# A vision tower on one core: four stages of the kernel rewritten together

**Trace summary.** The page is one execution under the profiler, slowest core; times in us unless marked ns, Lnnn a source line. Parts: engine busy times, 40 slices in busy tenths (PEclk is TensorE's granted clock), DMA queues, the critical chain, the costliest instruction groups (busy, mean ns, idle before and its releaser), DMA issues. The chain is left out here.

```text
span 3300.0 us, 40149 instructions
## 1 busy us (share of the span) xinstructions
PE 2909.6 (88%) x12437; PEld 2239.6 (68%) x12454; DVE 1855.9 (56%) x3823; ACT 977.8 (30%) x2527; POOL 860.4 (26%) x1371
## 2 busy tenths in 40 slices
PE   7959999996769999999999987899999999965555
PEld 5644555553658888888888876688888888853333
DVE  5847666663535555554554577534334345448887
ACT  1112222221223333332322321233333334424444
POOL 2555655653360000000000073522212122201221
PEclk9979999997589999999999998856556557758898
DMA  2130000000033323244545230000000000010000
GB/s 58 54 140 1 0 0 0 0 0 34 24 133 114 147 95 144 98 145 163 189 165 189 95 101 11 2 2 3 2 2 3 3 2 3 4 43 10 14 14 13
DMA packets 60001, 183.35 MB, mean 56 GB/s; under 512 B 8782, under 2 KB 47247, under 8 KB 53408
## 3 DMA queue, kind: packets, MB, share of 16 engines
q1 hardware_dynamic: 42784, 155.18, 13.0%
q0 software_dynamic: 6272, 16.85, 1.6%
q10 hardware_dynamic: 10880, 10.49, 0.9%
HBM read 148.85 MB, written 33.64 MB: 55 GB/s over the span
## 5 line engine op out<-in xcount | busy, mean ns | idle before, releaser
L1217 PE MATMUL ex_ps_up<-ex_xT,ex_wt 128*128 128x256 f32 x2560 | 573.0, 380 | 15.6 <-DMA ex_b<-experts_b_dram 15.6
L1217 PEld LDWEIGHTS ex_ps_up<-ex_xT,ex_wt 128*128 128x128 f32 x2560 | 481.4, 190 | 87.6 <-issue 21.9
L1189 POOL DMA_INDIRECT ex_routed<-ys_dram,place x66 | 66.5, 1007 | 939.9 <-DMA ys_dram<-ex_yrow 920.1
L1305 DVE SCALAR_TENSOR_TENSOR ex_gl<-ex_ps_up,ex_wt,ex_x 128x256 f32<-128x256 f32 x320 | 140.1, 479 | 266.2 <-ACT ex_x L1258 266.2
L577 PE MATMUL rec_ps_sk<-rec_T,rec_ident 128*128 128x256 f32 (+1 forms) x512 | 242.6, 647 | 12.9 <-DVE rec_T L710 12.9
L1693 POOL CAST at_pad<-qkv 128x64 fp32r (+1 forms) x512 | 105.1, 250 | 563.9 <-PE at_ps_n L1719 563.9
L1217 PE MATMUL ex_ps_up<-ex_xT,shared_w 128*128 128x256 f32 x1088 | 245.8, 383 | 3.9 <-DVE ex_glc L1309 3.3
L577 PE MATMUL rec_ps_sq<-rec_Tq,rec_ident 128*128 128x256 f32 (+1 forms) x512 | 244.1, 646 | 0.0
L1217 PEld LDWEIGHTS ex_ps_up<-ex_xT,shared_w 128*128 128x128 f32 x1088 | 207.6, 192 | 33.4 <-issue 4.4
L1258 ACT ACTIVATE ex_x<-ex_ps_up,ex_wt 128x256 f32<-128x256 f32 x320 | 134.4, 471 | 277.8 <-PE ex_ps_up L1217 277.8
L1833 DVE TENSOR_REDUCE at_mx<-at_ps_s 128x2 f32<-128x256 f32 x128 | 54.2, 424 | 271.0 <-PE at_ps_s L1743 270.9
(11 more groups left out here) (282 smaller groups left out, 5696.0 us busy)
## 6 DMA issues: line engine op xcount, KB each, us to landing
ex_wt<-experts_dram SPq DMA_DIRECT2D x40, 2568.0 KB, 8.9
xs_dram<-rec_zero_rows SPq DMA_DIRECT2D x10, 1024.0 KB, 12.1
ex_xrow<-xs_dram SPq DMA_DIRECT2D x40, 256.0 KB, 3.0
ys_dram<-ex_yrow ACTq DMA_DIRECT2D x40, 256.0 KB, 3.1
ex_b<-experts_b_dram SPq DMA_DIRECT2D x41, 128.0 KB, 3.2
tok_xa<-tok_x_dram SPq DMA_DIRECT2D x16, 260.0 KB
tok_xr<-tok_xr_dram SPq DMA_DIRECT2D x16, 256.0 KB, 2.7
out_dram<-ff_res SPq DMA_DIRECT2D x32, 128.0 KB, 1.7
```

Source lines behind the costliest of these rows:

```text
L1217: last = nc.tensor.matmul(ps_up[h % 2][:, w, k, :], w13[t.w][:, c, w, k, h * P:(h + 1) * P], xT[t.b][:, c, :], start=c == 0, stop=c == 1)
L1305: last = nc.vector.scalar_tensor_tensor(gl[:, k, :], ps_up[h % 2][:, 0, k, :], b13[t.w][:, h, 0, k:k + 1], x3[:, k, :], ALU.add, ALU.mult)
```

**Old kernel.**

| | us |
|---|---|
| median of 3 executions | 3280.63 (3276.67 to 3352.8) |
| the profiled execution, its own time | 3301.79 |
| its span | 3300.0 |
| TensorE busy | 2909.6 (88%) |
| VectorE busy | 1855.9 (56%) |
| ScalarE busy | 977.8 (30%) |
| GpSimd busy | 860.4 (26%) |
| recurrence, steady part | 224 to 760 |
| projection stage | 2000 to 2110 |
| attention, steady part | 2140 to 2940 |
| feed-forward: weight rounding, then tiles | 2942 to 2966, then to 3300 |

**Reference program.**

```python
# recurrence: 16 steps, 32 blocks of an 8x8 state for each row
k, v, q = (layernorm(x) @ W.T for W in (W_k, W_v, W_q))
def step(S, kvq):
    k_norm = k_t / (norm(k_t) + 1e-6)
    delta = v_t - einsum('bnij,bnj->bni', S, k_norm)
    S_new = tanh(S + einsum('bni,bnj->bnij', delta, k_norm))
    Sq = einsum('bnij,bnj->bni', S_new, q_t)
    return S_new, Sq * silu(Sq)
# attention: 16 heads of width 16, causal, 257 keys (class token and 256 tokens)
Q, K = rope(layernorm(x) @ W_Q.T), rope(layernorm(x) @ W_K.T)
x += softmax(causal(Q @ K.T / 4)) @ V @ W_O.T
# feed-forward with weights rounded to -1, 0, 1 and activations to 8 bits
wq = clip(round(w * s), -1, 1) / s          # s = 1 / mean(abs(w))
xq = clip(round(x * t), -128, 127) / t      # t = 127 / max(abs(x)) of a row
x += bitlinear(silu(bitlinear(x, w_gate)) * bitlinear(x, w_up), w_down)
```

**Modification.** Recurrence: the state and its products are laid out with j outermost; the first step skips the sum over a zero state; the rows are normalised by ScalarE with a scale and a shift that GpSimd computes; the gate needs two GpSimd operations instead of four.

Projection: rows normalised on ScalarE in the same way; the rounding of the feed-forward weights is moved here, between the first turns, and the rounded weights go through DRAM as BF16.

Attention: the class key becomes a key column beside the others; keys are copied by VectorE and queries by ScalarE; the value product is turned round, with the values as weights in zero-padded groups of 32 columns and the probabilities as moving data, so that the output comes transposed; denominators are transposed and applied once for each image; the order of the work is shifted across images.

Feed-forward: the prepared weights are loaded; the transposition of the attention output goes; two clips go; the projection of a later tile is added before the gate product, and the root comes before the last addition on GpSimd.

The diff, cut to its core:

```diff
 # recurrence
-        S = m.sb("S", [P, U, BW, BW])
+        S = m.sb("S", [P, BW, U, BW])
...
             def root(k):
                 rstd_steps.round(k)
                 pool.wait_ge(var_done, k + 1)
+                if not isinstance(k, int) or k > 0:
+                    pool.wait_ge(xn_done, k)
+                nc.gpsimd.tensor_tensor(shift[:, :], mv[:, :, 0], minus[:, :], ALU.mult)
                 rstd_steps.then_wait(nc.gpsimd.tensor_tensor(rstd[:, :], mv[:, :, 1], eps[:, :], ALU.add))
-                nc.gpsimd.tensor_tensor(rstd[:, :], rstd[:, :], mhalf[:, :], ALU.pow).then_inc(rstd_done, 1)
+                rstd_steps.then_wait(nc.gpsimd.tensor_tensor(rstd[:, :], rstd[:, :], mhalf[:, :], ALU.pow))
+                nc.gpsimd.tensor_tensor(shift[:, :], shift[:, :], rstd[:, :], ALU.mult).then_inc(rstd_done, 1)
...
-                out_steps.then_wait(nc.gpsimd.tensor_tensor(o[:, :, :], o[:, :, :], sqh[b][:, :, :], ALU.add))
-                out_steps.then_wait(nc.gpsimd.tensor_tensor(o[:, :, :], o[:, :, :], sq[b][:, :, :], ALU.mult))
...
-                    last = nc.tensor.matmul(out[:, 0:(hi - lo) * BW], ident[:, :], product[:, lo:hi, :, j],
+                    last = nc.tensor.matmul(out[:, 0:(hi - lo) * BW], ident[:, :],
+                                            product[:, j, lo:hi, :].rearrange("p u i -> p (u i)"),
                                             start=j == 0, stop=j == BW - 1)
...
+            def normalise(k, tiles):      # on ScalarE; in the projection stage likewise
+                if not isinstance(k, int) or k > 0:
+                    act.wait_ge(xT_done, k)
+                act.wait_ge(rstd_done, k + 1)
+                for s in range(2):
+                    last = nc.scalar.activation(xn[:, s, :], tiles(s), ACT.Identity, bias=shift[:, s:s + 1],
+                                                scale=rstd[:, s:s + 1])
+                last.then_inc(xn_done, 1)
...
-                steps.then_wait(nc.vector.tensor_tensor(t, over(delta[:, lo:hi], 3, BW), over(kn[b][:, lo:hi], 2, BW),
-                                                        ALU.mult))
+                steps.then_wait(nc.vector.tensor_tensor(t, over(delta[:, lo:hi], 1, BW), along_j(kn[b][:, lo:hi]), ALU.mult))
 # projection
+            def sum_parts():
+                for k in range(3):
+                    act.wait_ge(part_in[k], 16)
+                    last = nc.scalar.activation(wq[:, k, :], wf[:, k, :], ACT.Abs, accum_out=sums[:, k:k + 1])
+                last.then_inc(summed, 3)
...
-            all_turns(act, turn)
+            all_turns(act, turn, sum_parts, scale_parts, round_parts)
...
-            all_turns(dve, turn)
+            all_turns(dve, turn, invert_total, clip_parts)
 # attention
+                for hh in range(2):
+                    nc.tensor.matmul(ps_s[b][:, hh, 0:KC], q[hh][:, 1, :], k[hh][:, :], start=True, stop=False)
+                for hh in range(2):
+                    nc.tensor.matmul(ps_s[b][:, hh, KC:KC + 2 + P], q[hh][:, 0, :], k[hh][:, 0:2 + P],
                                      start=False, stop=False)
...
                 for hh in range(2):
-                    nc.tensor.matmul(ps_v[:, 0, h, :], p[:, hh, 0:P], v[0], start=True, stop=True)
-                    nc.tensor.matmul(ps_v[:, 1, h, :], p[:, hh, P:2 * P], v[0], start=True, stop=False)
-                    last = nc.tensor.matmul(ps_v[:, 1, h, :], p[:, hh, 2 * P:3 * P], v[1], start=False, stop=True)
+                    nc.tensor.matmul(to[hh], v[0][hh], p[:, hh, 0:2 * P], start=r in (0, 2), stop=False,
+                                     skip_group_check=True)
+                for hh in range(2):
+                    last = nc.tensor.matmul(to[hh][:, P:2 * P], v[1][hh], p[:, hh, 2 * P:3 * P],
+                                            start=False, stop=False, skip_group_check=True)
...
+            def copy_k(n, nb, r):
+                dve.wait_ge(q_copied, R * n + r + 2)
+                nc.vector.tensor_copy(kT[nb][:, r, 2:KC].rearrange("p (s t) -> p s t", s=2), ps_n[:, 1, :, :])\
+                    .then_inc(k_copied, 1)
 # feed-forward
+                sp.dma_start(wq[:, k, :, :], ternary[:, k, :].rearrange("p (c n) -> p c n", c=2)).then_inc(up_in, 16)
...
-                v.tensor_scalar(z[b][:, :], z[b][:, :], MAGIC - 128, MAGIC + 127, ALU.max, ALU.min)\
-                    .then_inc(zr_done, 1)
...
                 if exists(t + 1):
                     round_x(t + 1, 1 - b)
+                if exists(t + 2):
+                    add_projection(t + 2)
                 if exists(t):
                     multiply(t, b)
-                if exists(t + 2):
-                    add_projection(t + 2)
```

More of the change, by code:

```diff
@@ L1 @@
+import math
 from contextlib import ExitStack
@@ L459, in all_turns, with tiles_of @@
                 turn(n, n % 2)
+        def tiles_of(k):
+            if isinstance(k, int) and k == 0:
+                return lambda s: H[:, CLS + s, :]
+            return lambda s: H[:, bass.ds(2 * k - 2 + s, 1), :]
         block = stack.enter_context(nc.Block())
@@ L716, in change @@
                 steps = change_steps[g]
-                steps.round(n)
-                s, t = S[:, lo:hi], T[:, lo:hi]
-                dve.wait_ge(sk_done[g], n + 1)
+                if not isinstance(n, int) or n > 0:
+                    steps.round(n - 1)
+                s, t = S[:, :, lo:hi], T[:, :, lo:hi]
+                if isinstance(n, int) and n == 0:
+                    nc.vector.tensor_tensor(s, over(kvq[b][:, 1, lo:hi], 1, BW), along_j(kn[b][:, lo:hi]), ALU.mult)\
+                        .then_inc(pre_done[g], 1)
+                    return
+                dve.wait_ge(sk_done[g], n)
                 sk = ps_sk[g][:, 0:(hi - lo) * BW].rearrange("p (u j) -> p u j", j=BW)
                 steps.then_wait(nc.vector.tensor_tensor(delta[:, lo:hi], kvq[b][:, 1, lo:hi], sk, ALU.subtract))
-                steps.then_wait(nc.vector.tensor_tensor(t, over(delta[:, lo:hi], 3, BW), over(kn[b][:, lo:hi], 2, BW),
-                                                        ALU.mult))
+                steps.then_wait(nc.vector.tensor_tensor(t, over(delta[:, lo:hi], 1, BW), along_j(kn[b][:, lo:hi]), ALU.mult))
                 nc.vector.tensor_tensor(s, s, t, ALU.add).then_inc(pre_done[g], 1)
@@ L1404, in queries_keys_values, with by_pair @@
         keys_done = m.sem("keys_done")
+        cls_turned = m.sem("cls_turned")
         vcls_out = m.sem("vcls_out")
+        part_in = [m.sem(f"part_in{k}") for k in range(3)]
+        summed = m.sem("summed")
+        total_done = m.sem("total_done")
+        wscale_done = m.sem("wscale_done")
+        part_scaled = m.sem("part_scaled")
+        part_clipped = m.sem("part_clipped")
+        part_rounded = m.sem("part_rounded")
+        ternary_out = m.sem("ternary_out")
+        def by_pair(x):
+            return x.rearrange("p (q e t) j -> p q e t j", e=2, t=2)
         PAIRS = NT // 2
@@ L1410, in exists, with all_turns @@
             return not isinstance(k, int) or k <= last
-        def all_turns(engine, turn):
+        def all_turns(engine, turn, *extras):
             pairs = (PAIRS - 3) // 2
-            with engine.Fori(0, pairs) as i:
+            for k, extra in enumerate(extras):
+                turn(2 * k, 0)
+                turn(2 * k + 1, 1)
+                extra()
+            with engine.Fori(len(extras), pairs) as i:
                 turn(2 * i, 0)
@@ L1549, in moments @@
                 last.then_inc(var_done, 1)
[L1551 to L1557, removed]
-                last.then_inc(xp_done, 1)
             def rotate(k, b):
@@ L1641, in attention @@
         pv_done = m.sem("pv_done")
-        sc_less = m.sem("sc_less")
         pc_done = m.sem("pc_done")
+        vz_ready = m.sem("vz_ready")
+        prep_done = m.sem("prep_done")
+        acc_done = m.sem("acc_done")
+        rd_copied = m.sem("rd_copied")
         o_read = m.sem("o_read")
-        o_done = m.sem("o_done")
         def all_sequences(engine, sequence):
-            with engine.Fori(0, (NB - 2) // 2) as i:
+            sequence(0, 0)
+            sequence(1, 1)
+            with engine.Fori(1, NB // 2 - 1) as i:
                 sequence(2 * i, 0)
@@ L1715, in turn_qk @@
                 pe.wait_ge(padded, R * n + r + 1)
-                pe.wait_ge(qk_copied, R * n + r + 1)
+                pe.wait_ge(q_copied, R * n + r + 1)
+                pe.wait_ge(k_copied, R * n + r + 1)
+                if r == 1 and later(n, 2):
+                    pe.wait_ge(rd_copied, n - 1)
                 for a in range(2):
@@ L1760, in values @@
-            def values(n, r):
-                if r == 0:
+                pe.wait_ge(pT_copied, R * n + r + 1)
+                for hh in range(2):
+                    for c, col in enumerate((KC + 2, 2, 2 + P)):
+                        last = nc.tensor.transpose(ps_t[:, hh, c * P:(c + 1) * P],
```

(89 more changed lines are left out.)

506 lines of the change are left out of this document (257 added, 249 removed).

**Predicted.** Stages run one after the other, each saving up to what its next-slowest engine needs. Savings of 145, 265, 75 and 18 us less 5 lost, about 500 us, led to 2780 us, range 2660 to 2940.

**Effect.** Run time went down by 19.3%.

The kernel after takes 2651.61 us in the median of ten runs (2650.11 to 2654.58). Its ratio to the kernel before is 0.8069, with a 95% interval of 0.8049 to 0.8088. The kernel before scatters more: in its ten runs it took 3276.67 to 3363.88 us, 3328.61 in the median. The ratio counts only the fast ones of these, 3276.67 to 3306.16 us.

What follows compares the result with a forecast made beforehand.

Steps and rivals of the forecast that it cites:

- recurrence 145 us saved: Recurrence: with j outermost, TensorE needs about 21 us a step in place of 33, VectorE bounds it; 16 steps save 145 us.
- attention 265: Attention: a head pair takes 4.2 us in place of 6.25, over 128 pairs, saving 265 us.
- the feed-forward turns 75: Feed-forward: two clips go and earlier projection shortens the wait for the root; 2.2 us a turn, 75 us saved.
- its weight rounding 18: Feed-forward: the 24 us of weight rounding shrink to a load, saving 18 us.
- 5 lost in the projection: Projection: normalising on ScalarE gains little and the weight rounding now lies there, so 5 us are lost.
- That more streaming would raise the clock: Attention: the turned value product streams 256 and 128 columns, which should raise TensorE's clock from 0.58.
- with waits I put the pair at 4.2 us: Attention: a head pair, waits included, takes 4.2 us in place of 6.25; 265 us saved.
- Its estimate of TensorE, about 3 us a pair: Attention: with the value product turned, class matmuls gone and a higher clock, TensorE needs about 3 us a pair.
- VectorE was put at 3.2 us: Attention: VectorE, with the copy of the keys, needs 3.2 us a head pair.
- The allowance of 1.0 us for waits: Attention: waits lift a head pair from VectorE's 3.2 us to 4.2 us.
- Contiguous products were to cost 0.24 us a pass: Recurrence: passes adding up along j, once contiguous, cost what the projection's do, 0.238 us in place of 0.475.
- a step was to take 24.5 us: Recurrence: VectorE bounds the step with 22 us of work; with waits it takes 24.5 us.

**Why the prediction was right in sign and too small.**

The prediction gave 2780 us, with 2660 to 2940, against a time before of 3280.63. The measured 2651.61 lies 8 us under the range. It summed five terms: recurrence 145 us saved, attention 265, the feed-forward turns 75, its weight rounding 18, and 5 lost in the projection. The traces give 177, 390, 67, 23 and 5. Some of its products are rounded up: 33 less 24.5 us over 16 steps is 136 (144 with the 33.5 that 536 us over 16 give), 6.25 less 4.2 over 128 pairs 262, and 2.2 over 33 turns 73.

The main cause of the outcome is attention: 390 of the 651 us between the two spans. TensorE there was saturated at a granted clock of 0.58, busy 790 of 801 us, with VectorE and ScalarE waiting. Two edits carry most of it. With the value product alone turned round in the kernel before (constants standing in for the values), attention fell from 792 to 537 us and the clock rose to 0.84. With the score matmuls alone reordered, so that the two heads' passes stand side by side, it fell to 583 us at a clock of 0.73. Both together gave 478 us, 314 of the 388 us by which the stage from first to last exponential shrank. Each is a single execution, and the old stage itself, judged by the whole times, varies by about 90 us from one to another, so these gains are good to a few tens of us. The remaining 75 us came with the rest of the attention edit, and their cause stays open. There the longest wait for the maxima falls from 7.0 to 2.0 us, but that this wait is the 75 us was only argued. A second candidate is the class key: with both edits the clock still averaged 0.84 and fell behind each image's burst of 16 two-column class matmuls, which the new kernel no longer has; its clock is 0.99. In the new kernel, putting only the old value product back cost 92 us, with the clock still at 0.87: what turning the product is worth depends on what else holds the clock down.

That more streaming would raise the clock was right, and a run shows it apart from any saving of work. With every old value pass made eight times as wide, same loads and same order, the stage fell from 792 to 588 us and the clock rose from 0.58 to 0.86. The Trainium skill, in "TensorE: Matmul & The Clock Gate" (Part 1), says that the throttled state is the default and that activity releases it. The trace agrees, with the reading that a TensorE which the profile shows as 99% busy can still sit at the lower of the two levels, 1.2 GHz. Two stretches of the kernel before, 16 us at the upper level and then 197 at the lower:

```profile
core 0: us, PE busy (x) PEld busy (x) DVE busy (x) ACT busy (x) POOL busy (x), PEclk, DMA share, GB/s
...
2492.00:2508.00 16.00, 15.55 (x127) 14.11 (x126) 8.41 (x18) 8.10 (x32) 5.48 (x24) 1.00 0.00 0
2509.00:2706.00 197.00, 195.73 (x822) 171.74 (x823) 75.66 (x170) 64.58 (x256) 39.40 (x166) 0.50 0.01 3
```

The step that failed is "with waits I put the pair at 4.2 us". Its estimate of TensorE, about 3 us a pair, was close (363 us for 127 pairs, 2.86), in part by luck: it held nothing for the reordered scores, which take 0.62 us less a pair at full clock (1.28 and 0.66 us in the old kernel with turned values). VectorE was put at 3.2 us and measured 2.79 (354 us for 127). It took 2.63 before (334 us for 127), so the copies that came and the class operations that went, among them a maximum of 0.18 us a pair, added only 0.16 on balance. The allowance of 1.0 us for waits was 0.39. Together the pair took 3.18 us, 1.02 us less than forecast, and that is 130 us over the stage. The prediction also did not name the reordered scores, which are worth 208 us by themselves in the old kernel: of TensorE's work it named the value product and the class matmuls and left the scores as they were.

Recurrence: the mechanism and the size of a step were right. Contiguous products were to cost 0.24 us a pass and cost 0.23 to 0.265, VectorE was to become the bound and is busy 95% of the stretch, and a step was to take 24.5 us and takes 24.6, from 34.7. With only the layout put back the kernel took 2809.93 us, 158 more, and the stage 167 us more, of 177 gained. The Trainium skill, in "Advanced Engine Details and Errata" (SBUF Cachelines), says that SBUF reads lose speed when each access falls into another 16-byte cacheline; the products before lay 32 bytes apart, and the trace agrees, with 0.47 us against 0.23. The term was 32 us too small. The traces give 10.1 us for each of the 14 steps in between, 142 us. Some 17 us more come off at the start, where the first step now skips the product and the sum over a zero state, and another 17 behind the last addition to the state (49 us before, 32 after); neither was priced by itself.

Feed-forward: a turn went from 9.48 to 7.39 us, 2.09 where 2.2 was forecast. The preparation of the weights shrank by 23 us: the first statistics come 5.4 us after the start of the block where they came after 28.8. The projection's loss of 5 us was met; the stage as a whole gained nothing from normalising on ScalarE. How much of the loss is the weight rounding and how much the slower rows on ScalarE (0.59 us each, 0.41 on VectorE) was not tried.

**What to carry to other kernels.**

Read the granted clock of a stage before its busy share: here a TensorE saturated at a clock of 0.58 meant passes that were too narrow and too serial, and widening them alone paid 203 us, pairing the scores alone 208. Matmuls over few rows ran side by side here only when those on different rows of the array stood next to each other in the program. And edits that lifted the same limit did not add up: 255 and 208 us by themselves gave 314 together.

**What the runs showed of the hardware.**

More work in less time: eight times the streamed columns in the value passes made the stage 203 us shorter, by the clock, which rose from 0.58 to 0.86.

The clock fell behind bursts of very narrow matmuls. In the kernel before, each fall inside attention begins within 1 us of the start of an image's 16 two-column class matmuls, and the longest last 198 us. With the value passes widened it falls at every image too, but is back after 10 us. In the new kernel, without the bursts, it does not fall between 1976 and 2373 us. That the burst causes the fall was not tried by itself, and it is not the only cause: in the new kernel with the old value product put back, without bursts, the clock falls for short times as well and averages 0.87.

Two matmuls of 48 rows each, on rows 0 to 47 and 64 to 111, ran together when issued one after the other: 0.39 us for both passes of 258 columns, as long as one alone lasts (0.388 us in the mean of 256). In the kernel before with turned values the six score matmuls of a pair took 1.28 us ordered by head and 0.66 us ordered across heads. Not all of that is the sharing of the array: the two masks, which use all 128 rows, take 0.23 us together when they stand side by side and 0.22 us each when they do not, for a reason that stays open. The Trainium skill, in "TensorE: Matmul & The Clock Gate" (Part 3), describes matmuls on different row groups as running concurrently; the trace agrees for the pairs of 48 rows.

Two of GpSimd's small operations became slow when VectorE became the bound. The rows of GpSimd in the recurrence, from 300 to 550 us, first in the kernel after (VectorE busy 95% of the stage):

```profile
L522 POOL TENSOR_TENSOR rec_shift<-rec_shift,rec_rstd 128x2 f32<-128x2 f32 x11 | 20.4, 1859 | 0.9
L538 POOL COPY rec_ocls<-rec_o 32x8 f32 x10 | 20.2, 2023 | 1.7 <-POOL H L536 1.7
```

and with only the layout put back (VectorE busy 66%):

```profile
L522 POOL TENSOR_TENSOR rec_shift<-rec_shift,rec_rstd 128x2 f32<-128x2 f32 x7 | 1.4, 197 | 0.5
...
L538 POOL COPY rec_ocls<-rec_o 32x8 f32 x7 | 1.3, 181 | 1.2 <-POOL H L536 1.2
```

The same copy of 32x8 elements takes 2023 ns in place of 181, the same product of 128x2 elements 1859 in place of 197. The Trainium skill, in "SBUF — State Buffer" (SBUF: two separate sides), says that VectorE and GpSimd share a port pair that one of them holds for a whole instruction; VectorE's products here last 2.3 us, and the trace fits that. One step of the kernel after, VectorE first:

```profile
419.24 3.36 DVE L733 TENSOR_TENSOR rec_T<-rec_S,rec_kn 128x2048 f32<-128x2048 f32 x1
422.53 0.68 DVE L717 TENSOR_REDUCE rec_ss<-rec_ksq 128x65 f32<-128x520 f32 x1
...
423.58 2.36 DVE L750 TENSOR_TENSOR rec_T<-rec_delta,rec_kn 128x2112 f32<-128x2112 f32 x1
...
417.37 3.09 POOL L536 TENSOR_TENSOR H<-H,rec_o 128x512 f32 x1 [0.19 <-POOL rec_o L534]
420.62 2.02 POOL L538 COPY rec_ocls<-rec_o 32x8 f32 x1 [0.17 <-POOL H L536]
422.87 0.20 POOL L519 TENSOR_TENSOR rec_shift<-rec_mv,rec_minus 128x2 f32<-128x2 f32 x1 [0.22 <-POOL rec_ocls L538]
...
424.08 1.90 POOL L522 TENSOR_TENSOR rec_shift<-rec_shift,rec_rstd 128x2 f32<-128x2 f32 x1
```

Both slow operations end within 0.05 us of the end of a VectorE product (422.64 and 422.60, 425.98 and 425.94 us), while a product of the same 128x2 elements that falls beside a reduction takes 0.20. It also goes the other way: VectorE's product that starts under GpSimd's addition of 3.09 us takes 3.36 us in place of 2.36. The slow pair adds 3.5 us of GpSimd to a step. The step is still bound by VectorE, busy 335 of 354 us against GpSimd's 306.
